# A recommendation tower on eight cores: four whole and eight split tables in place of six and six, and GpSimd writes the last one-hots

## The chip, the cores and the metric

The kernel runs on the 8 cores of one Trainium2 chip. Each core takes 256 of the 2048 samples and runs the same program on them; nothing passes between cores. The time is the device time of the slowest core, in microseconds (us).

The engines are called PE (TensorE, matmuls), DVE (VectorE), ACT (ScalarE), POOL (GpSimd) and SP (SyncE, which only issues transfers here).

## What is computed

For each sample there are 26 rows out of 26 embedding tables (128 columns) and one dense row. All pairs of the 27 rows are multiplied (dot products), and these 351 numbers with the dense row go through three layers.

```python
e = jnp.stack([tbl_0[ids[:, 0]], tbl_1[ids[:, 1]], ..., tbl_25[ids[:, 25]]], axis=1)
combined = jnp.concatenate([dense_features[:, None, :], e], axis=1)
interactions = jnp.einsum('bfd,bgd->bfg', combined, combined)
iu, ju = jnp.triu_indices(27, k=1)
h = jnp.concatenate([interactions[:, iu, ju].reshape(z.shape[0], -1), dense_features], axis=1)
h = jnp.maximum(h @ W_top1 + b_top1, 0.0)     # 479 x 512
h = jnp.maximum(h @ W_top2 + b_top2, 0.0)     # 512 x 256
y = h @ W_top3                                # 256 x 1
```

Twelve tables have 1000 rows; the other fourteen have 1250 to 125000.

## The kernel before, in words

**Two ways to fetch a row.** The 14 large tables are gathered: POOL issues 28 indirect DMAs (14 tables, two halves of 128 samples), each of which brings one row to each partition; PE transposes them in groups of four or three, the step `("rows", h, k)` (group k of half h). The 12 small tables are "selected" on PE without a gather, the step `("select", x)`: the whole table lies in SBUF in 8 chunks of 128 rows, and for each chunk a one-hot matrix (128 rows by 256 samples) is the moving operand, so that the 8 products added in PSUM are the wanted rows, already transposed.

**One-hots.** DVE writes them (`write_one_hot`, step `("one_hot", n)`): it compares the ids of a couple of tables (tables 2n and 2n+1, 2 x 256 samples, spread to all partitions in `ids_all`) with a partition's row number. A couple has 8 chunks of 512 columns. Couples 0 to 2 are written in two instructions of 256 columns a chunk (`FINE`), the others in one of 512. They lie in a ring of `OH` = 25 slots, so a slot is used again when the couple in it has been selected (`table_selected`).

**Whole and split tables.** Tables 0 to 5 (`WHOLE` = 6) are used as fp32 matmuls, of which each leaves two records in the trace (16 a table). Tables 6 to 11 are split: ACT rounds a table to its high part (`high_table`, step `("high", x)`), DVE subtracts to get the low part (`low_table`, step `("low", x)`), and PE multiplies each chunk by high and by low (16 matmuls a table as well, each a single pass). The parts lie in rings of `RING` = 3 tables; a high table waits until the table three before it has been selected.

**Transfers.** SP issues them in a fixed order: ids, the whole tables one by one, then the split tables in couples of 1 MB into `STAGES` = 3 buffers, and, once the whole tables have been selected, the weights of the first two layers into the same memory (`shared`).

**Order of the work.** Four lists at the top of the file, written by hand, set the order on PE, ACT and DVE (`PE_ORDER`, `ACT_ORDER`, `DVE_ORDER`); POOL has its own loop of gathers, each behind a pause: a memset of an idle tile of 192 columns and a wait for it. An engine works strictly in its order, so a step that waits holds back all behind it. The rows found go from PSUM to `features` by ACT (`("selected", n)` for a couple, `("rows", h, k)` for a group) through three PSUM banks in turn, and a later step on PE waits until ACT has emptied its bank.

**After the selection.** When the rows of half 0 and all selected rows are there, PE makes the gram matrices of half 0 (`("gram", 0)`, 128 small matmuls), transposes the last two groups of half 1, makes those of half 1, and the layers follow, half by half. Rows (1,2) and (1,3) are needed only for gram 1.

## Time and profile before

| what | us |
|---|---|
| median of 3 runs (77.67 to 78.48) | 77.76 |
| the profiled execution, slowest core | 76.82 |
| span of the slowest core (7) in it, first to last instruction | 75.0 |
| spans of the other cores | 72.9 to 74.7 |

The time of a run is some 1.8 us more than the slowest core's span, which is what lies around the program. The profile is one execution, 0.9 us below the median of the runs. "Records" are instructions in the trace; a matmul's record is longer than its distance from the next one, since matmuls overlap. An idle time stands in brackets behind the first instruction after it, with what ended it; "issue" means that the profile shows nothing that it waited for.

### The profile page before, as it was taken

The page shows a single profiled execution, that of the slowest core. Times are in us where ns is not written, and L with a number is a line of the kernel's source. Part 1 is how long each engine was busy: PE and PEld are TensorE (multiplying, and loading weights), DVE is VectorE, ACT ScalarE, POOL GpSimd, SP SyncE. Part 2 cuts the span into 40 slices and gives each one's busy share as a digit, 9 for nine tenths or more (in the row PEclk, how much of TensorE's full clock was granted, in tenths as well). Part 3 has the DMA queues.
Part 4 walks back from the last instruction along what each step waited for, and adds up shares of the span by engine and source line. Part 5 has one row for each costly group of instructions (what it writes and reads, how often), then busy time and mean ns, then how long its engine had stood idle before and what let it go on. Part 6 is the DMA issues. An engine that isn't in the chain of part 4 may idle for free.

```text
span 75.0 us, 1498 instructions; the slowest of 8 cores (72.9 to 75.0 us)
## 1 busy us (share of the span) xinstructions
PE 63.6 (85%) x594; PEld 55.4 (74%) x594; DVE 49.0 (65%) x112; ACT 24.0 (32%) x57; POOL 38.8 (52%) x62
## 2 busy tenths in 40 slices
PE   0294999999997999989999993699599699789990
PEld 0122788888885889879999992689498599689750
DVE  0499999999999999999823600002997999100111
ACT  2396000000008907173568511300540224332110
POOL 4288878887888888888888788700000000000000
PEclk9999999999999999999999999999999999999999
DMA  0669999999999962103999221110000000000000
GB/s 5 36 131 330 341 286 304 273 312 304 310 365 354 358 248 61 35 0 49 234 354 347 64 66 39 44 35 0 0 9 0 0 9 0 4 0 0 0 0 1
DMA packets 4485, 9.95 MB, mean 133 GB/s; under 512 B 1079, under 2 KB 1848, under 8 KB 4478
## 3 DMA queue, kind: packets, MB, share of 16 engines
q1 hardware_dynamic: 3570, 8.01, 33.8%
q0 software_dynamic: 896, 1.84, 9.5%
q8 instruction: 4, 0.07, 0.4%
q14 instruction: 3, 0.02, 0.1%
q10 hardware_dynamic: 12, 0.01, 0.1%
HBM read 9.86 MB, written 0.00 MB: 131 GB/s over the span
## 4 chain that ended last, share of the span: by engine, by line
PE 57%; DMA 23%; SPq 6%; issue 5%; ACT 5%; DVE 1%
PE ps L344 25%; DMA staging<-in_select 23%; PE ps L361 11%; PE ps L385 10%; PE ps L394 5%; SPq L245 3%; PE ps L318 3%; ACT features L448 2%; ACT table_hi L442 1%; ACT shared L480 1%; PE ps L403 1%; PE ps L372 1%; ACT features L455 1%; SPq L257 1%; SPq L242 1%
## 5 line engine op out<-in xcount | busy, mean ns | idle before, releaser
L288 POOL DMA_INDIRECT rows_sb<-in_tbl,ids_sb x28 | 28.8, 1028 | 9.1 <-POOL idle L286 4.6
L539 DVE TENSOR_SCALAR one_hot<-ids_all,row_number 128x256 fp32r<-128x256 int32 (+1 forms) x72 | 28.1, 465 | 0.0
L344 PE MATMUL ps<-one_hot,shared 128*128 128x256 f32 x96 | 24.1, 412 | 1.5 <-ACT ids_all L434 1.0
L344 PEld LDWEIGHTS ps<-one_hot,shared 128*128 128x128 f32 x96 | 19.7, 209 | 5.8 <-ACT ids_all L434 1.9
L551 DVE STREAM_TRANSPOSE pairs<-ps 32x544 f32<-32x544 f32 (+1 forms) x16 | 9.8, 613 | 10.0 <-PE ps L361 9.6
L344 PE MATMUL ps<-one_hot,table_hi 128*128 128x256 f32 x48 | 12.0, 290 | 0.3 <-ACT features L448 0.3
L442 ACT CAST table_hi<-staging 128x1024 fp32r<-128x1024 f32 x6 | 6.3, 1049 | 17.4 <-DMA staging<-in_select 16.0
L344 PE MATMUL ps<-one_hot,table_lo 128*128 128x256 f32 x48 | 11.7, 282 | 0.0
L361 PE MATMUL ps<-features 128*64 128x52 f32 x256 | 8.6, 223 | 2.9 <-issue 1.9
L361 PEld LDWEIGHTS ps<-features 128*64 128x64 f32 x256 | 8.1, 138 | 3.5 <-issue 2.5
L344 PEld LDWEIGHTS ps<-one_hot,table_hi 128*128 128x128 f32 x48 | 9.2, 191 | 0.5 <-ACT features L448 0.5
L524 DVE TENSOR_TENSOR table_lo<-staging,table_hi 128x1024 fp32r<-128x1024 f32 x6 | 7.2, 1230 | 3.1 <-ACT table_hi L442 3.1
L286 POOL MEMSET idle<- 128x192 f32 x27 | 9.2, 342 | 0.0
L344 PEld LDWEIGHTS ps<-one_hot,table_lo 128*128 128x128 f32 x48 | 9.2, 191 | 0.0
L385 PE MATMUL ps<-shared 128*128 128x128 f32 (+1 forms) x64 | 7.6, 277 | 1.4 <-ACT shared L480 1.4
L385 PEld LDWEIGHTS ps<-shared 128*128 128x128 f32 (+1 forms) x64 | 7.3, 191 | 1.9 <-issue 1.9
L455 ACT COPY features<-ps 128x512 f32<-128x512 f32 (+1 forms) x8 | 4.6, 587 | 10.7 <-PE ps L318 10.7
L306 PE MATMUL ps<-select_rows_h,identity_h 6*128 6x512 f16 x6 | 2.7, 624 | 3.2 <-DVE select_rows_h L574 3.2
L448 ACT COPY features<-ps 128x512 f32<-128x512 f32 x6 | 3.7, 612 | 4.3 <-PE ps L344 4.3
L318 PE MATMUL ps<-identity,rows_sb 128*128 128x128 f32 x30 | 4.5, 274 | 0.0
L486 ACT ACTIVATE shared<-ps 128x128 f32<-128x128 f32 x8 | 2.2, 278 | 6.0 <-PE ps L385 6.0
L569 DVE COPY y_sb<-ps 1x128 f32<-1x128 f32 x2 | 0.6, 278 | 5.4 <-PE ps L403 5.4
(29 smaller groups left out, 28.8 us busy)
## 6 DMA issues: line engine op xcount, KB each, us to landing
staging<-in_select SPq DMA_DIRECT2D x3, 1024.0 KB
shared<-in_select SPq DMA_DIRECT2D x5, 512.0 KB
shared<-in_w SPq DMA_DIRECT2D x1, 1024.0 KB
shared<-in_select SPq DMA_DIRECT2D x2, 256.0 KB
shared<-in_w SPq DMA_DIRECT2D x1, 512.0 KB
rows_sb<-in_tbl,ids_sb POOLq DMA_INDIRECT x28
rows_sb<-in_dense SPq DMA_DIRECT2D x1, 128.0 KB
select_rows<-in_select_ids ACTq DMA_DIRECT2D x1, 12.0 KB
```

What stands on the lines that cost most here:

```text
L286: nc.gpsimd.memset(idle[:, :], 0.0).then_inc(idle_written, 1)
L288: nc.gpsimd.indirect_dma_start(rows_sb[:, h, r, :], None, gather_tables[r - 1], bass.IndirectOffsetOnAxis(ids_sb[:, h, r - 1:r], 0)).then_ ...
L318: last = nc.tensor.transpose(ps[:, bank, (r - first) * P:(r - first + 1) * P], rows_sb[:, h, r, :], identity[:, :])
L344: last = nc.tensor.matmul(ps[:, bank, (x % 2) * BATCH:(x % 2 + 1) * BATCH], part, of, start=(c == 0 and i == 0), stop=(c == chunks_of[x] - ...
L361: last = nc.tensor.matmul(ps[2 * QUADRANT * t:2 * QUADRANT * (t + 1), gram_first[h] + n // PER_BANK, to:to + WIDTH], features[:, q:q + 2, ...
L385: last = nc.tensor.matmul(ps[:, layer_1_bank[h][m], 0:P], w1_sb[0:k, c, m * P:(m + 1) * P], x_sb[0:k, c, columns(h)], start=(c == order[0] ...
L442: nc.scalar.copy(table_hi[:, (x - WHOLE) % RING, 0:chunks_of[x], :].rearrange("p c d -> p (c d)"), staged_table(x)).then_inc(table_hi_read ...
L448: nc.scalar.copy(by_feature[:, ROWS + 2 * n:ROWS + 2 * n + 2, :, :], ps[:, bank, :].rearrange("p (f q j) -> p f q j", f=2, j=2)).then_inc( ...
L455: nc.scalar.copy(by_feature[:, first:end, half_pairs(h), :], ps[:, bank, 0:(end - first) * P].rearrange("p (f q j) -> p f q j", f=end - fi ...
L524: nc.vector.tensor_tensor(table_lo[:, i, 0:n, :].rearrange("p c d -> p (c d)"), staged_table(x), table_hi[:, i, 0:n, :].rearrange("p c d - ...
L539: last = nc.vector.tensor_scalar(to[:, part], ids_all[:, n, part], row_number[kinds.index(k)][:, c:c + 1], None, ALU.is_equal)
L551: nc.vector.transpose(pairs[h][quadrant, first:end, :], products[:, at + first - 1:at + end - 1, :, :]).then_inc(pairs_written, 1)
```

## The change

- `WHOLE` goes from 6 to 4: tables 4 and 5 are split as well. Their couple is loaded in one transfer of 1 MB, and the last couple's load has to wait until a staging buffer is free (`table_split`).
- DVE writes every chunk of one-hots in one instruction of 512 columns, and only those of couples 0 to 4. The ring has 16 slots, and 8 slots of their own follow for couple 5.
- POOL writes the one-hots of couple 5 in 16 instructions of 256 columns (`write_half_chunk`), each in place of a pause (memset and wait) ahead of gathers 3 to 18. Gathers 0 to 2 have no pause, the last nine keep theirs. The first write waits until the ids of couple 5 are spread and the row numbers are there.
- The three lists have a new order. On PE the groups of rows move behind other tables, and rows (1,1) stand behind table 11 and no longer ahead of it.
- `shared` is smaller; the weights wait for four selected tables in place of six.

```diff
-WHOLE = 6
+WHOLE = 4
+POOL_FROM = 3
...
 DVE_ORDER = [
-    ("one_hot", 0), ("one_hot", 1), ("one_hot", 2), ("one_hot", 3), ("one_hot", 4), ("low", 6), ("low", 7),
-    ("low", 8), ("one_hot", 5), ("low", 9), ("low", 10), ("low", 11), ("pairs", 0), ("pack", 0),
+    ("one_hot", 0), ("one_hot", 1), ("one_hot", 2), ("low", 4), ("low", 5), ("low", 6), ("one_hot", 3), ("low", 7),
+    ("one_hot", 4), ("low", 8), ("low", 9), ("low", 10), ("low", 11), ("pairs", 0), ("pack", 0),
...
-    FINE = 3
-    OH = 25
+    OH = 16
+    POOL_COUPLE = COUPLES - 1
+    POOL_WRITES = 2 * chunks_of[2 * POOL_COUPLE]
...
+    def slot(n, c):
+
+        return OH + c if n == POOL_COUPLE else (one_hot_at[n] + c) % OH
...
-        one_hot = sb("one_hot", [P, OH, 2, BATCH], fp32r)
+        one_hot = sb("one_hot", [P, OH + CH, 2, BATCH], fp32r)
...
+            def write_half_chunk(i):
+                c, t = i // 2, i % 2
+                if i == 0:
+                    pool.wait_ge(row_number_ready, len(kinds))
+                    pool.wait_ge(ids_ready, POOL_COUPLE + 1)
+                k = chunks_of[2 * POOL_COUPLE]
+                nc.gpsimd.tensor_scalar(one_hot[:, slot(POOL_COUPLE, c), t, :],
+                                        ids_all[:, POOL_COUPLE, t * BATCH:(t + 1) * BATCH],
+                                        row_number[kinds.index(k)][:, c:c + 1], None, ALU.is_equal
+                                        ).then_inc(one_hot_by_pool, 1)
...
-                        if (h, r) != (0, 1):
+                        n = GATHERED * h + r - 1
+                        if POOL_FROM <= n < POOL_FROM + POOL_WRITES:
+                            write_half_chunk(n - POOL_FROM)
+                        elif n >= POOL_FROM:
                             nc.gpsimd.memset(idle[:, :], 0.0).then_inc(idle_written, 1)
-                            pool.wait_ge(idle_written, GATHERED * h + r - 1)
+                            pool.wait_ge(idle_written, n - POOL_FROM - POOL_WRITES + 1)
...
-                    if x % 2 == 0:
+                    if n == POOL_COUPLE:
+                        pe.wait_ge(one_hot_by_pool, 2 * c + x % 2 + 1)
+                    elif x % 2 == 0:
                         pe.wait_ge(one_hot_ready, one_hot_at[n] + c + 1)
...
-                    to = one_hot[:, at % OH, :, :].rearrange("p t b -> p (t b)")
-                    parts = [slice(0, BATCH), slice(BATCH, 2 * BATCH)] if n < FINE else [slice(0, 2 * BATCH)]
-                    for part in parts:
-                        last = nc.vector.tensor_scalar(to[:, part], ids_all[:, n, part],
-                                                       row_number[kinds.index(k)][:, c:c + 1], None, ALU.is_equal)
-                    last.then_inc(one_hot_ready, 1)
+                    nc.vector.tensor_scalar(one_hot[:, slot(n, c), :, :].rearrange("p t b -> p (t b)"), ids_all[:, n, :],
+                                            row_number[kinds.index(k)][:, c:c + 1], None, ALU.is_equal
+                                            ).then_inc(one_hot_ready, 1)
```

How this moves the work on DVE, from the first one-hots to the last low table, before (TENSOR_SCALAR is a one-hot, TENSOR_TENSOR a low table; `128x256` is half a chunk, `128x512` a chunk):

```order
L539 TENSOR_SCALAR one_hot<-ids_all,row_number 128x256 x48
L539 TENSOR_SCALAR one_hot<-ids_all,row_number 128x512 x16
L524 TENSOR_TENSOR table_lo<-staging,table_hi 128x1024 x3
L539 TENSOR_SCALAR one_hot<-ids_all,row_number 128x512 x8
L524 TENSOR_TENSOR table_lo<-staging,table_hi 128x1024 x3
```

and now:

```order
L562 TENSOR_SCALAR one_hot<-ids_all,row_number 128x512 x24
L550 TENSOR_TENSOR table_lo<-staging,table_hi 128x1024 x3
L562 TENSOR_SCALAR one_hot<-ids_all,row_number 128x512 x8
L550 TENSOR_TENSOR table_lo<-staging,table_hi 128x1024
L562 TENSOR_SCALAR one_hot<-ids_all,row_number 128x512 x8
L550 TENSOR_TENSOR table_lo<-staging,table_hi 128x1024 x4
```

Two low tables have come in, eight chunks of one-hots have gone, and the one-hots of couples 3 and 4 (the groups of eight) stand between low tables 6, 7 and 8.

On POOL the loop of gathers, before, from the first gather:

```order
L288 DMA rows_sb<-in_tbl,ids_sb 128x128
L286 MEMSET idle 128x192
L288 DMA rows_sb<-in_tbl,ids_sb 128x128
L286 MEMSET idle 128x192
L288 DMA rows_sb<-in_tbl,ids_sb 128x128
L286 MEMSET idle 128x192
```

and now:

```order
L312 DMA rows_sb<-in_tbl,ids_sb 128x128 x3
L297 TENSOR_SCALAR one_hot<-ids_all,row_number 128x256
L312 DMA rows_sb<-in_tbl,ids_sb 128x128
L297 TENSOR_SCALAR one_hot<-ids_all,row_number 128x256
L312 DMA rows_sb<-in_tbl,ids_sb 128x128
L297 TENSOR_SCALAR one_hot<-ids_all,row_number 128x256
```

The writes stand where the pauses were; sixteen of them are followed by the nine pauses that stay.

## Rows read from the trace of the kernel before

**Rows 1.** The page, part 1: busy us of each engine (share of the span) and instructions
```profile
PE 63.6 (85%) x594; PEld 55.4 (74%) x594; DVE 49.0 (65%) x112; ACT 24.0 (32%) x57; POOL 38.8 (52%) x62
```

**Rows 2.** Core 7, chain that ended last: start us, us, what ended the wait there
```profile
28.20 0.44 PE ps L318 x4
28.63 3.47 PE ps L344 x16
...
34.94 0.33 PE ps L318 x3
35.27 3.83 PE ps L344 x32
...
45.73 1.89 issue
47.62 1.41 PE ps L361 x40
```

**Rows 3.** Core 7, timeline of ACT: start us, us, what [idle before <-releaser]
```profile
22.87 1.05 ACT L442 CAST table_hi<-staging 128x1024 fp32r<-128x1024 f32 x1 [15.96 <-DMA staging<-in_select]
23.82 0.60 ACT L448 COPY features<-ps 128x512 f32<-128x512 f32 x1
```

**Rows 4.** Core 7, PE by windows: us, busy (records), granted clock, DMA share, GB/s
```profile
6.97:12.15 5.18, 5.18 (x12) 1.00 1.02 318
12.15:19.92 7.77, 7.77 (x37) 1.00 1.00 303
```

**Rows 5.** Core 7, timeline of DVE
```profile
4.72 23.60 DVE L539 TENSOR_SCALAR one_hot<-ids_all,row_number 128x256 fp32r<-128x256 int32 x64
28.25 3.48 DVE L524 TENSOR_TENSOR table_lo<-staging,table_hi 128x1024 fp32r<-128x1024 f32 x3
31.64 4.49 DVE L539 TENSOR_SCALAR one_hot<-ids_all,row_number 128x512 fp32r<-128x512 int32 x8
```

**Rows 6.** Core 7, timeline of POOL
```profile
1.11 0.29 POOL L279 TENSOR_SCALAR_AFFINE_SELECT identity<-identity 128x128 f32<-128x128 f32 x1
...
8.02 0.96 POOL L288 DMA_INDIRECT rows_sb<-in_tbl,ids_sb  x1 [0.27 <-POOL idle L286]
...
21.42 0.44 POOL L286 MEMSET idle<- 128x192 f32 x1
...
28.79 1.49 POOL L288 DMA_INDIRECT rows_sb<-in_tbl,ids_sb  x1 [0.27 <-POOL idle L286]
...
30.82 1.73 POOL L288 DMA_INDIRECT rows_sb<-in_tbl,ids_sb  x1 [0.27 <-POOL idle L286]
...
34.93 0.95 POOL L288 DMA_INDIRECT rows_sb<-in_tbl,ids_sb  x1 [0.27 <-POOL idle L286]
...
41.11 0.27 POOL L286 MEMSET idle<- 128x192 f32 x1
...
47.62 0.95 POOL L288 DMA_INDIRECT rows_sb<-in_tbl,ids_sb  x1 [0.27 <-issue]
```

**Rows 7.** Core 1, timeline of PE at rows (1,3)
```profile
51.39 0.55 PE L318 MATMUL ps<-identity,rows_sb 128*128 128x128 f32 x3 [1.60 <-DMA rows_sb<-in_tbl,ids_sb]
```

**Rows 8.** Core 0, timeline of PE at gram 0
```profile
46.38 4.05 PE L361 MATMUL ps<-features 128*64 128x52 f32 x128 [0.72 <-issue]
```

**Rows 9.** Core 4, timeline of PE in gram 0
```profile
47.94 0.36 PE L361 MATMUL ps<-features 128*64 128x52 f32 x5 [0.36 <-issue]
48.70 0.39 PE L361 MATMUL ps<-features 128*64 128x52 f32 x6 [0.41 <-issue]
49.46 2.13 PE L361 MATMUL ps<-features 128*64 128x52 f32 x63 [0.36 <-issue]
```

**Rows 10.** Core 3, timeline of PE at table 4
```profile
24.75 3.72 PE L344 MATMUL ps<-one_hot,shared 128*128 128x256 f32 x16 [2.54 <-ACT features L448]
```

More of the change, by code:

```diff
@@ L11 @@
 SCALAR_PACKS = 6
-WHOLE = 6
+WHOLE = 4
+POOL_FROM = 3
 PE_ORDER = [
-    ("spread", 0), ("select", 0), ("select", 1), ("select", 2), ("rows", 0, 0), ("select", 3), ("select", 4),
-    ("rows", 0, 1), ("select", 5), ("rows", 0, 2), ("select", 6), ("rows", 0, 3), ("select", 7), ("select", 8),
-    ("rows", 1, 0), ("select", 9), ("select", 10), ("rows", 1, 1), ("select", 11), ("gram", 0), ("rows", 1, 2),
+    ("spread", 0), ("select", 0), ("select", 1), ("select", 2), ("rows", 0, 0), ("select", 3), ("rows", 0, 1),
+    ("select", 4), ("select", 5), ("rows", 0, 2), ("select", 6), ("select", 7), ("rows", 0, 3), ("select", 8),
+    ("select", 9), ("rows", 1, 0), ("select", 10), ("select", 11), ("rows", 1, 1), ("gram", 0), ("rows", 1, 2),
     ("rows", 1, 3), ("gram", 1), ("turn", 0), ("layer_1", 0), ("layer_2", 0),
@@ L22 @@
     ("ids", 0), ("ids", 1), ("ids", 2), ("ids", 3), ("ids", 4), ("ids", 5),
-    ("high", 6), ("selected", 0), ("high", 7), ("rows", 0, 0), ("selected", 1), ("rows", 0, 1),
-    ("high", 8), ("selected", 2), ("rows", 0, 2), ("dense", 0), ("high", 9), ("rows", 0, 3), ("selected", 3),
-    ("high", 10), ("rows", 1, 0), ("dense", 1), ("high", 11), ("selected", 4), ("rows", 1, 1),
-    ("selected", 5), ("rows", 1, 2), ("rows", 1, 3), ("pack", 0), ("x", 0),
+    ("high", 4), ("high", 5), ("selected", 0), ("high", 6), ("rows", 0, 0), ("selected", 1), ("rows", 0, 1),
+    ("high", 7), ("selected", 2), ("high", 8), ("rows", 0, 2), ("dense", 0), ("high", 9), ("selected", 3),
+    ("high", 10), ("rows", 0, 3), ("high", 11), ("selected", 4), ("rows", 1, 0), ("dense", 1), ("selected", 5),
+    ("rows", 1, 1), ("rows", 1, 2), ("rows", 1, 3), ("pack", 0), ("x", 0),
     ("relu_1", 0), ("pack", 1), ("x", 1), ("relu_2", 0), ("relu_1", 1), ("relu_2", 1)]
 DVE_ORDER = [
-    ("one_hot", 0), ("one_hot", 1), ("one_hot", 2), ("one_hot", 3), ("one_hot", 4), ("low", 6), ("low", 7),
-    ("low", 8), ("one_hot", 5), ("low", 9), ("low", 10), ("low", 11), ("pairs", 0), ("pack", 0),
+    ("one_hot", 0), ("one_hot", 1), ("one_hot", 2), ("low", 4), ("low", 5), ("low", 6), ("one_hot", 3), ("low", 7),
+    ("one_hot", 4), ("low", 8), ("low", 9), ("low", 10), ("low", 11), ("pairs", 0), ("pack", 0),
     ("pairs", 1), ("pack", 1), ("relu_2", 0), ("result", 0), ("relu_2", 1), ("result", 1)]
@@ L147, in dlrm_tower @@
         row_number = [sb(f"row_number{k}", [P, k], fp32) for k in kinds]
-        one_hot = sb("one_hot", [P, OH, 2, BATCH], fp32r)
-        shared = sb("shared", [P, WHOLE * 8 * D], fp32)
-        table_whole = shared[:, :].rearrange("p (x c d) -> p x c d", x=WHOLE, d=D)
+        one_hot = sb("one_hot", [P, OH + CH, 2, BATCH], fp32r)
+        LATE = KC * (HID1 + BATCH) + M1 * HID2 + HALVES * (M1 + M2) * P
+        shared = sb("shared", [P, max(WHOLE * CH * D, LATE)], fp32)
+        table_whole = shared[:, 0:WHOLE * CH * D].rearrange("p (x c d) -> p x c d", x=WHOLE, d=D)
         places = [0]
@@ L158, in late @@
             places.append(places[-1] + n)
-            assert places[-1] <= WHOLE * 8 * D
+            assert places[-1] <= max(WHOLE * CH * D, LATE)
             return shared[:, places[-2]:places[-1]]
@@ L193, in dlrm_tower @@
         one_hot_ready = sem("one_hot_ready")
+        one_hot_by_pool = sem("one_hot_by_pool")
+        row_number_ready = sem("row_number_ready")
         table_selected = sem("table_selected")
@@ L576, in _ @@
             for i in range(len(kinds)):
-                last = nc.vector.tensor_copy(row_number[i][:, :], row_number_i[i][:, :])
+                nc.vector.tensor_copy(row_number[i][:, :], row_number_i[i][:, :]).then_inc(row_number_ready, 1)
             nc.vector.memset(features[:, :, F:SLOTS_F, :], 0.0)
```

2 lines of the change are left out of this document (1 added, 1 removed).

## The prediction

> **What bounds the kernel now.** I read the busy shares first [rows 1]: PE 85% of the span, VectorE (DVE) 65%, POOL 52%. A share of a span that has several stages says little, so the chain that ended last comes next [rows 2]. It has three parts. Up to 22.87 us it is transfers: couple 3 of the tables, the first that is split, lands, and ScalarE (ACT), which had waited 15.96 us for it [rows 3], can make its high part. From about 24.5 to 45.73 us it is PE, table after table: two whole tables, then six split ones. Last come the gram matrices and the layers. The change touches the first two parts. The remainder, from gram 0 to the end, keeps its code.
>
> What a table costs PE is read from the chain [rows 2]: a whole table is 3.47 us (16 records), two split ones are 3.83 us (32 records), so 1.92 each. At the start PE is slower: 12 records in 5.18 us, then 37 in 7.77 [rows 4], though the granted clock is shown as 1.00 in both. 0.43 us against 0.21 us a record is the ratio of TensorE's two levels, 1.2 and 2.4 GHz. Nothing in the change touches that stretch: three whole tables still come first.
>
> DVE and POOL are next to the bound. DVE has no idle time from 4.72 to 36.1 us [rows 5]: a chunk of one-hots costs 2 x 0.3 us in halves of 256 columns (48 instructions are what is left of 23.60 us after 16 of 0.56) and 0.56 us in 512 columns (4.49 / 8); a low table costs 1.16 us (3.48 / 3). POOL's last gather starts at 47.62 us [rows 6], and on core 1 PE waits 1.60 us for its rows, until 51.39 us [rows 7].
>
> **The change part by part.**
> *Tables 4 and 5 split.* On PE this takes away 2 x (3.47 - 1.92) = 3.1 us. It adds two high tables on ACT (1.05 us each), which was idle for 15.96 us before 22.87 [rows 3], so they are free; and two low tables on DVE, 2 x 1.16 = 2.3 us. Their transfer keeps the same place in SP's queue. The load of couple 5 is now behind a wait for low 5 (about 23.5 us), with the small constants and both weight loads queued behind it; the loads of couples 3 and 4 are still in flight then, so I price it at nothing; if it were late, low 10 would wait, and it has about 8 us of cover.
>
> *DVE in 512 columns, couple 5 to POOL.* DVE saves 24 x 0.05 = 1.2 us and then 8 x 0.56 = 4.5 us. With the added lows, it has 3.4 us less work. But the ring of one-hots falls from 25 slots to 16, so couple 2's first one must wait until table 1 is done on PE. Table 1 ends near 16.4 us (three tables end at 12.15 + 7.77 = 19.92, less one of 3.47 [rows 2, 4]); DVE would be there at 4.72 + 16 x 0.56 = 13.7. DVE loses up to 2.7 us, which costs the path nothing: one-hots 2 end at 20.9, lows 4 and 5 at 23.2, and low 6 can't begin before ACT has made high 6, at 22.87 + 1.05 = 23.9.
>
> *From there there are two races, and the slower decides.* PE: after high 6 ACT copies rows (0,0) and then couple 1, whose PSUM bank table 4 needs (0.60 us by its record, 0.5 to the next start [rows 3]), and table 4 starts at 25.0. Tables 4 to 7 are 4 x 1.92 and two groups of transposed rows 0.44 + 0.33 [rows 2], so PE stands before table 8 at 33.4 us. DVE: low 6 ends at 25.1, one-hots 3 at 29.6, low 7 at 30.7, one-hots 4 at 35.2, low 8 at 36.4. PE must have low 8 to start table 8, since the table has both parts added chunk by chunk. So PE waits 3.0 us. The 3.1 us that splitting saves return here as a wait; DVE is the bound from 23.9 to 36.4. Then tables 8 to 11 and rows (1,0), 4 x 1.92 + 0.44 = 8.1 us, lead to 44.5, against 45.5 for the same point before (the 45.73 of the chain less the tail of the last matmul). That is 1.0 us gained. The rows (1,1) now stand behind table 11, where PE was waiting anyway for the last copy (the 1.89 us of "issue" [rows 2]); so they cost nothing more.
>
> *POOL's writes, unknown.* No row shows such a write. From below: a memset of 192 columns takes 0.27 us [rows 6] and reads nothing. From above: the affine select, which reads and writes 128 columns, takes 0.29 us [rows 6], so twice that, 0.58, for 256; and nothing excludes a slower one, up to the 0.95 us of a gather. I take 0.45 us, between the nearest rows. That the engines get in one another's way is visible: the memset takes 0.27 us when DVE is idle and 0.44 when it writes 512 columns, and a gather takes 0.95 us alone but 1.49 and 1.73 while low tables run [rows 5, 6]. As a write can stand in front of low 6 and of low 7, I charge each with half a write, 0.2 us: 0.4 us. Bounds: 0, and 1.0 us if each also slows the one-hots between.
> The Trainium skill (SBUF — State Buffer, SBUF: two separate sides) has a GpSimd instruction and a DVE one with two SBUF inputs exclude each other for a whole instruction; the gathers at 1.49 and 1.73 us agree, and by it each of the two lows could be late by a full write, 0.9 us in sum instead of 0.4, for a forecast of 77.7.
> The Trainium skill (GPSIMD Engine Reference, Engine selection) calls GpSimd roughly line-rate with one input and about half VectorE's speed with two; at 2.6 cycles an element and 1.2 GHz (its Elementwise section) my estimate would be 0.55 us for a write, and this speaks against the change, as the third rival shows; no row here shows it.
>
> *POOL's own end.* The first three gathers lose their pauses; rows (0,0), their only reader, are asked for at 19.9 us, so this is worth nothing. Before, 16 gathers took from 8.02 to 34.93 us, 1.68 each [rows 6]. Now the first write can start when the last ids are spread, about 6.9 us, and 16 rounds of 0.95 + 0.45 + 0.2 (waiting on DVE as the memset does) are 25.6 us; lows 4 to 7 stretch gathers by about 0.5 each, 2.0. So gather 19 starts near 35.1, as before; the later lows add about 1 us, and the last gather starts near 48.7 in place of 47.62. It is needed after gram 0. On the slowest core, whose gram 0 would start at 47.62 - 0.6 = 47.0 and end some 4.4 us on, this just fits; on quicker cores it makes a wait, but only up to the slowest one's time.
>
> **Sum.** -1.0 + 0.4 = -0.6 us. The profiled execution took 76.82 us with a span of 75.0; it would be 76.2. The median of the runs is 77.76, 0.9 above it, so 77.2 us. A measurement tells about 1% (0.78 us) from no change.
>
> **The rivals.**
> 1. *The writes are short and harmless, and the slowest core loses its stall too.* The full 1.0 us comes, and more: core 7 is idle for 1.89 us ahead of gram 0 and core 0 for 0.72 [rows 2, 8], and core 4 stops three times inside gram 0, 1.13 us in sum [rows 9], for no reason that the profile names. If the new rhythm spares one of these, 77.76 - 1.5 = 76.3. For it: other cores don't have them. Against: the instructions are the same in number. 25%, about 76.5.
> 2. *DVE is late by a full write at each low, or the tail pins the time.* All gain goes: 77.8. 13%.
> 3. *Slower: POOL becomes the bound.* Place: rows (1,3), before gram 1. Price: 16 writes are in a row on the gathers' queue, so each 0.1 us of a write adds 1.6 us to the last gather. It decides from about 0.5 us a write; at 0.58, twice the affine select, it is 16 x 0.13 = 2.1 us later than at 0.45, of which some 1.7 shows past what just fits: 77.2 + 1.7 = 78.9; at 0.65 it is 80. For it: core 1 waits there already. Against: the memset's pace. 22%.
> 4. *Slower: PE doesn't come back at full pace from the 3 us pause.* At the start it had 5.18 us at half pace, a loss of half of it, 2.6 us [rows 4]; on a core without a stall 1 us of this is hidden, so 77.2 + 1.6 to 2.6. On core 3 PE paused 2.54 us before 24.75 and then took 3.72 us for a table, full pace [rows 10]; the new pause is longer than any here. 10%, 79.2.
>
> **How the numbers follow.** The forecast (DVE the bound, -0.6 us) has 30%. Faster by over 1%: the first rival and a quarter of the forecast, 0.32. Slower by over 1%: the third and fourth, 0.32. Within 1%: 0.36. The range runs from 76.3 (first rival's full size) to 79.9 (a write of 0.65 us). The forecast's own range is 76.8 to 77.7.
>
> **What would show it.** Right: a PE wait of about 3 us before table 8, released by low 8; no such wait before tables 5 to 7; a DVE stall of up to 2.7 us before one-hots 2; POOL's writes at 0.4 to 0.5 us; the last gather starting at 48 to 49 us. Wrong: writes of over 0.55 us with a PE wait before rows (1,3); records of 0.21 us in place of 0.12 us spacing after table 8 starts; or low 8 done by 35 us, which would mean that DVE's one-hots run faster than 0.56 us once the memsets are gone.

## The result, and the profile after

The changed kernel takes 90.5 us (median of 4 runs, 90.20 to 92.05) where the kernel before takes 77.72 in the same comparison (76.76 to 78.48): a ratio of 1.168, 95% interval 1.153 to 1.183. The forecast was 77.2 us with a range of 76.3 to 79.9. It was wrong by 13 us, and the range was wrong too. All eight cores are slower: spans of 85.6 to 88.4 us against 72.9 to 75.0. In some runs the cores of one die are slower at a lower granted clock; ratios and intervals leave these out, medians and ranges do not.

The page of the changed kernel, part 1 and the row of the granted clock from part 2, the two rows of the chain from part 4 and POOL's two groups from part 5:

```profile
PE 68.5 (78%) x594; PEld 59.8 (68%) x594; DVE 44.5 (50%) x82; ACT 26.3 (30%) x59; POOL 54.1 (61%) x60
...
PEclk9999999999999955589999999555555999999999
...
POOL 49%; PE 33%; issue 9%; DMA 5%; ACT 1%; DVE 1%
POOL rows_sb L312 27%; POOL one_hot L297 22%; PE ps L387 15%; PE ps L411 9%; PE ps L420 4%; DMA rows_sb<-in_tbl,ids_sb 3%; PE ps L342 3%; DMA ids_sb<-in_ids 2%; ACT shared L506 1%; PE ps L429 1%; PE ps L398 1%; POOL idle L310 1%; DVE shared L587 0%; DVE y_sb L592 0%
...
L312 POOL DMA_INDIRECT rows_sb<-in_tbl,ids_sb x28 | 31.6, 1128 | 7.3 <-issue 5.0
...
L297 POOL TENSOR_SCALAR one_hot<-ids_all,row_number 128x256 fp32r<-128x256 int32 x16 | 19.2, 1203 | 0.6
```

Before, POOL was busy 38.8 us [rows 1] and none of the chain's rows was POOL's [rows 2]. Now it has 54.1 us, and half the chain is POOL: gathers 27% and writes 22%. A write takes 1.20 us on average, where the prediction had taken 0.45. The fives in the clock's row are stretches at 1.2 GHz in place of 2.4, and they lie behind two of PE's idle times.

The chain that ended last on core 7, the core of [rows 2] (start us, us, what):

```profile
6.80 1.42 POOL one_hot L297
8.39 1.03 POOL rows_sb L312
...
60.96 2.44 DMA rows_sb<-in_tbl,ids_sb
63.45 0.89 PE ps L342 x3
64.34 0.62 issue
64.96 6.39 PE ps L387 x128
```

From the ids' arrival to 60.96 us the chain is POOL's queue alone: write, gather, write, gather, then nine gathers with their old pauses. Then the last rows land, PE transposes them, ACT copies them, and gram 1 starts at 64.96. Neither the transfers of the tables nor PE's tables nor DVE is in it, and these were the bound in [rows 2].

POOL's timeline on core 0, answering to [rows 6]:

```profile
14.11 0.95 POOL L297 TENSOR_SCALAR one_hot<-ids_all,row_number 128x256 fp32r<-128x256 int32 x1
...
16.30 1.04 POOL L297 TENSOR_SCALAR one_hot<-ids_all,row_number 128x256 fp32r<-128x256 int32 x1
...
20.86 2.04 POOL L297 TENSOR_SCALAR one_hot<-ids_all,row_number 128x256 fp32r<-128x256 int32 x1
23.08 1.92 POOL L312 DMA_INDIRECT rows_sb<-in_tbl,ids_sb  x1 [0.17 <-issue]
...
48.02 1.03 POOL L312 DMA_INDIRECT rows_sb<-in_tbl,ids_sb  x1 [0.17 <-issue]
...
61.57 0.95 POOL L312 DMA_INDIRECT rows_sb<-in_tbl,ids_sb  x1 [0.27 <-issue]
```

and DVE's on the same core, answering to [rows 5]:

```profile
4.33 7.74 DVE L562 TENSOR_SCALAR one_hot<-ids_all,row_number 128x512 fp32r<-128x512 int32 x16
15.35 4.55 DVE L562 TENSOR_SCALAR one_hot<-ids_all,row_number 128x512 fp32r<-128x512 int32 x8 [3.28 <-PE ps L370]
19.83 2.36 DVE L550 TENSOR_TENSOR table_lo<-staging,table_hi 128x1024 fp32r<-128x1024 f32 x2
22.86 1.23 DVE L550 TENSOR_TENSOR table_lo<-staging,table_hi 128x1024 fp32r<-128x1024 f32 x1 [0.67 <-ACT table_hi L468]
...
33.59 1.21 DVE L550 TENSOR_TENSOR table_lo<-staging,table_hi 128x1024 fp32r<-128x1024 f32 x1
39.41 1.56 DVE L550 TENSOR_TENSOR table_lo<-staging,table_hi 128x1024 fp32r<-128x1024 f32 x1 [4.61 <-issue]
```

The two are read side by side. At 14.11 us DVE is idle and the write takes 0.95 us, the price with nothing beside it. At 16.30 DVE writes one-hots and it takes 1.04. At 20.86 DVE has two low tables until 22.19, and it takes 2.04; the gather at 23.08 meets low 6 and takes 1.92. From the first write (6.95 us) to the end of the sixteenth gather behind one (49.05) it is 42.1 us, 2.63 a round, against 1.68 before [rows 6].

PE on core 7, where its waits were long or its clock fell, answering to [rows 2, 7, 8]:

```profile
35.34 1.11 PE L342 MATMUL ps<-identity,rows_sb 128*128 128x128 f32 x4 [5.26 <-DMA rows_sb<-in_tbl,ids_sb]
...
52.98 0.89 PE L342 MATMUL ps<-identity,rows_sb 128*128 128x128 f32 x4 [2.84 <-DMA rows_sb<-in_tbl,ids_sb]
53.80 5.30 PE L387 MATMUL ps<-features 128*64 128x52 f32 x128
...
63.45 0.89 PE L342 MATMUL ps<-identity,rows_sb 128*128 128x128 f32 x3 [3.72 <-DMA rows_sb<-in_tbl,ids_sb]
64.96 6.39 PE L387 MATMUL ps<-features 128*64 128x52 f32 x128 [0.62 <-issue]
```

PE now waits for gathers at rows (0,2), (1,1) and (1,3), 11.8 us in sum. The windows of core 7 show what the clock did in the two grams (us, busy, granted clock, DMA share, GB/s):

```profile
53.80:58.90 5.10, 5.10 (x129) 0.72 0.16 42
64.90:71.30 6.40, 6.34 (x129) 0.58 0.01 3
```

**Where the 13.3 us of core 7 are.** The last gather starts at 60.96 in place of 47.62 us [rows 6]: +13.3. Before, gram 1 came 6.1 us behind that start (53.75, the row below), since PE was still at gram 0; now 4.0 us (64.96 - 60.96): -2.1. Gram 1 takes 6.39 us against 4.36: +2.0. The layers behind it take 16.9 us in both. PE's timeline of the kernel before at gram 1, core 7:

```profile
53.75 4.36 PE L361 MATMUL ps<-features 128*64 128x52 f32 x128 [0.78 <-ACT features L455]
```

So the delay of POOL's queue is as large as the whole difference; a slack that was used up and a slower gram 1 are about equal and opposite.

### The profile page after: what moved, and what is told of

Same layout as the page of the kernel before. It is cut to its first block, busy times and chain, and to the rows that moved or that the text cites. A ratio compares the mean times of both kernels' runs of the same rounds, so it can differ in the third digit from the quotient of the medians.

```text
span 88.4 us, 1472 instructions; the slowest of 8 cores (85.6 to 88.4 us)
## 1 busy us (share of the span) xinstructions
PE 68.5 (78%) x594; PEld 59.8 (68%) x594; DVE 44.5 (50%) x82; ACT 26.3 (30%) x59; POOL 54.1 (61%) x60
## 4 chain that ended last, share of the span: by engine, by line
POOL 49%; PE 33%; issue 9%; DMA 5%; ACT 1%; DVE 1%
POOL rows_sb L312 27%; POOL one_hot L297 22%; PE ps L387 15%; PE ps L411 9%; PE ps L420 4%; DMA rows_sb<-in_tbl,ids_sb 3%; PE ps L342 3%; DMA ids_sb<-in_ids 2%; ACT shared L506 1%; PE ps L429 1%; PE ps L398 1%; POOL idle L310 1%; DVE shared L587 0%; DVE y_sb L592 0%
## 5 line engine op out<-in xcount | busy, mean ns | idle before, releaser
L562 DVE TENSOR_SCALAR one_hot<-ids_all,row_number 128x512 fp32r<-128x512 int32 x40 | 20.9, 595 | 3.3 <-PE ps L370 3.3
L297 POOL TENSOR_SCALAR one_hot<-ids_all,row_number 128x256 fp32r<-128x256 int32 x16 | 19.2, 1203 | 0.6
L370 PE MATMUL ps<-one_hot,table_hi 128*128 128x256 f32 x64 | 17.2, 305 | 0.9 <-ACT features L474 0.9
L370 PE MATMUL ps<-one_hot,shared 128*128 128x256 f32 x64 | 16.8, 428 | 0.0
L370 PE MATMUL ps<-one_hot,table_lo 128*128 128x256 f32 x64 | 16.7, 297 | 0.0
L370 PEld LDWEIGHTS ps<-one_hot,shared 128*128 128x128 f32 x64 | 13.8, 219 | 3.1 <-ACT ids_all L460 0.8
L387 PE MATMUL ps<-features 128*64 128x52 f32 x256 | 13.7, 270 | 2.0 <-issue 1.2
L387 PEld LDWEIGHTS ps<-features 128*64 128x64 f32 x256 | 12.2, 182 | 3.8 <-issue 2.8
L370 PEld LDWEIGHTS ps<-one_hot,table_hi 128*128 128x128 f32 x64 | 13.3, 208 | 1.1 <-ACT features L474 1.1
L468 ACT CAST table_hi<-staging 128x1024 fp32r<-128x1024 f32 x8 | 8.3, 1045 | 17.2 <-DMA staging<-in_select 12.8
L370 PEld LDWEIGHTS ps<-one_hot,table_lo 128*128 128x128 f32 x64 | 13.3, 208 | 0.0
L342 PEld LDWEIGHTS ps<-identity,rows_sb 128*128 128x128 f32 x30 | 4.3, 170 | 11.6 <-DMA rows_sb<-in_tbl,ids_sb 11.3
```

The source lines that it names most:

```text
L297: nc.gpsimd.tensor_scalar(one_hot[:, slot(POOL_COUPLE, c), t, :], ids_all[:, POOL_COUPLE, t * BATCH:(t + 1) * BATCH], row_number[kinds.ind ...
L342: last = nc.tensor.transpose(ps[:, bank, (r - first) * P:(r - first + 1) * P], rows_sb[:, h, r, :], identity[:, :])
L370: last = nc.tensor.matmul(ps[:, bank, (x % 2) * BATCH:(x % 2 + 1) * BATCH], part, of, start=(c == 0 and i == 0), stop=(c == chunks_of[x] - ...
L387: last = nc.tensor.matmul(ps[2 * QUADRANT * t:2 * QUADRANT * (t + 1), gram_first[h] + n // PER_BANK, to:to + WIDTH], features[:, q:q + 2, ...
L468: nc.scalar.copy(table_hi[:, (x - WHOLE) % RING, 0:chunks_of[x], :].rearrange("p c d -> p (c d)"), staged_table(x)).then_inc(table_hi_read ...
L562: nc.vector.tensor_scalar(one_hot[:, slot(n, c), :, :].rearrange("p t b -> p (t b)"), ids_all[:, n, :], row_number[kinds.index(k)][:, c:c ...
```

## The experiments

### Which part of the change costs the time

Theory P: POOL's queue, with 16 writes at 0.95 us and more, carries nearly all of it. Theory S: it is something in the split, the ring of 16 slots, or the clock.

**e2: the kernel before with POOL's writes alone.** Six whole tables and DVE's halves stay; the ring has 17 slots, and couple 5 its own 8.

```diff
-                        if (h, r) != (0, 1):
+                        n = GATHERED * h + r - 1
+                        if POOL_FROM <= n < POOL_FROM + POOL_WRITES:
+                            write_half_chunk(n - POOL_FROM)
+                        elif n >= POOL_FROM:
                             nc.gpsimd.memset(idle[:, :], 0.0).then_inc(idle_written, 1)
...
-    ("low", 8), ("one_hot", 5), ("low", 9), ("low", 10), ("low", 11), ("pairs", 0), ("pack", 0),
+    ("low", 8), ("low", 9), ("low", 10), ("low", 11), ("pairs", 0), ("pack", 0),
```

> The kernel before, with one part of the change: POOL writes couple 5's one-hots ahead of gathers 3 to 18 (a ring of 17 slots and 8 of their own; six whole tables and halves of 256 columns as before). Theory P (POOL's writes of 1.0 to 1.2 us lengthen its queue, and the last gather sets the end): the last gather starts near 60 us in place of 47.6, and the time is 88 to 91 us. Theory S (the split of tables 4 and 5, the ring and the new order cost the time): 77 to 79 us.

Measured: 89.96 us (88.45 to 91.52, 4 runs) beside 77.79, as theory P has it. POOL's group on its slowest core:

```profile
L296 POOL TENSOR_SCALAR one_hot<-ids_all,row_number 128x256 fp32r<-128x256 int32 x16 | 17.8, 1113 | 0.7 <-issue 0.2
```

The last gather starts at 58.9 to 60.6 us on the eight cores. The writes alone make nearly the whole of the loss, 12.2 of the 12.8 us.

**e3: the changed kernel with POOL's writes undone.** DVE writes couple 5 between low 9 and low 10, POOL has its 27 pauses again; the split, the ring of 16 and the orders of the change stay.

```diff
-                        n = GATHERED * h + r - 1
-                        if POOL_FROM <= n < POOL_FROM + POOL_WRITES:
-                            write_half_chunk(n - POOL_FROM)
-                        elif n >= POOL_FROM:
+                        if (h, r) != (0, 1):
                             nc.gpsimd.memset(idle[:, :], 0.0).then_inc(idle_written, 1)
-                            pool.wait_ge(idle_written, n - POOL_FROM - POOL_WRITES + 1)
+                            pool.wait_ge(idle_written, GATHERED * h + r - 1)
...
-    ("one_hot", 4), ("low", 8), ("low", 9), ("low", 10), ("low", 11), ("pairs", 0), ("pack", 0),
+    ("one_hot", 4), ("low", 8), ("low", 9), ("one_hot", 5), ("low", 10), ("low", 11), ("pairs", 0), ("pack", 0),
```

> The changed kernel with POOL's part undone: DVE writes couple 5's one-hots too, between low 9 and low 10, and all 27 pauses are back. Theory P: the last gather starts at 47 to 48 us again; what is left is DVE's chain, one-hots 5 adding 4.5 us to it, so gram 0 at about 48 us and 79 to 80 us in all. Theory S: within 2% of 90.5 us.

Measured: 78.01 us (77.62 to 78.76), ratio to the kernel before 1.011, interval 0.997 to 1.024; better than theory P had it. The loss goes with the writes, as theory P says, and what is left of the change (with couple 5 back on DVE) is worth nothing that can be measured. PE on core 0, at table 8 and gram 0:

```profile
35.83 0.55 PE L365 MATMUL ps<-one_hot,table_hi 128*128 128x256 f32 x1 [2.01 <-issue]
...
46.95 4.05 PE L382 MATMUL ps<-features 128*64 128x52 f32 x128 [0.29 <-issue]
```

and DVE there, whose low 8 is the first of the two:

```profile
24.58 4.49 DVE L557 TENSOR_SCALAR one_hot<-ids_all,row_number 128x512 fp32r<-128x512 int32 x8
29.00 1.20 DVE L545 TENSOR_TENSOR table_lo<-staging,table_hi 128x1024 fp32r<-128x1024 f32 x1
30.12 4.48 DVE L557 TENSOR_SCALAR one_hot<-ids_all,row_number 128x512 fp32r<-128x512 int32 x8
34.53 2.34 DVE L545 TENSOR_TENSOR table_lo<-staging,table_hi 128x1024 fp32r<-128x1024 f32 x2
```

Low 8 ends near 35.7 us, and table 8 starts at 35.83 after 2.01 us. The profile calls this wait "issue", but DVE's row beside it names what was late. This is the race that the prediction worked out, with 36.4 us and 3.0 us. Core 0's windows behind the wait show a second price of it:

```profile
35.80:37.80 2.00, 1.97 (x9) 0.50 0.23 78
37.80:39.80 2.00, 2.00 (x15) 0.71 0.12 33
```

Table 8 runs at half the clock, 9 records in 2 us; by the granted clock the two windows lose 2.0 x 0.50 + 2.0 x 0.29 = 1.6 us. From 39.8 us on it is 1.00 again, and gram 0 at 46.95 has its full pace.

**e9: half the writes.** POOL writes chunks 4 to 7 of couple 5 (8 writes), DVE the other four; 8 pauses come back.

```diff
-    POOL_WRITES = 2 * chunks_of[2 * POOL_COUPLE]
+    FIRST = 4
+    POOL_WRITES = 2 * (chunks_of[2 * POOL_COUPLE] - FIRST)
```

> The changed kernel, in which POOL writes only chunks 4 to 7 of couple 5 (8 writes ahead of gathers 3 to 10), and DVE the other four, between low 9 and low 10. Theory P: each write with its gap costs POOL 1.0 us more than a pause, so 8 less of them bring the last gather from 61 to 53 us, and the time falls by 7 to 8.5 us to 82 to 83.5 us. If POOL's queue were not the cause: 89 to 92 us.

Measured: 84.85 us (84.09 to 85.78, 6 runs), ratio 1.090, interval 1.077 to 1.102. The last gather starts at 52.8 to 56.2 us, on core 0 at 53.1 against 61.57 with 16 writes and 47.6 with none. The time follows the number of writes: 77.8, 84.85, 90.5 for 0, 8 and 16. It lies 1.3 us above the expected range, so POOL's queue is not all of it here: on cores 4 to 7 gram 1 starts 5.4 to 8.1 us behind the last gather, not 4.0, because gram 0 before it took 7.7 to 8.9 us.

### Why a write takes 0.95 us

**e6: POOL reads ids in fp32.** ACT copies couple 5's ids to an fp32 tile for it, in place of int32.

```diff
-                nc.scalar.copy(ids_all[:, n, :], ps[:, n, :])
+                nc.scalar.copy(ids_pool[:, :] if n == POOL_COUPLE else ids_all[:, n, :], ps[:, n, :])
```

> The changed kernel, with couple 5's ids handed to POOL as fp32 (ACT copies them to a tile of their own), so that a write reads fp32 and not int32. If the conversion of int32 makes the write slow: 0.45 us a write in place of 0.95 to 1.04, the last gather near 50 us, 79 to 82 us in all. If the write costs the same for either type: about 1.0 us, and 89 to 91.5 us.

Measured: 91.19 us (90.92 to 91.97), ratio 1.179, interval 1.162 to 1.196; the writes still take 0.945 us alone and 1.045 beside one-hots. Reading integers isn't the price.

**e4: each write as two of 128 columns.**

```diff
-                nc.gpsimd.tensor_scalar(one_hot[:, slot(POOL_COUPLE, c), t, :],
-                                        ids_all[:, POOL_COUPLE, t * BATCH:(t + 1) * BATCH],
+                for part in range(2):
+                    last = nc.gpsimd.tensor_scalar(one_hot[:, slot(POOL_COUPLE, c), t, part * P:(part + 1) * P],
+                                        ids_all[:, POOL_COUPLE, t * BATCH + part * P:t * BATCH + (part + 1) * P],
...
```

> The changed kernel with each of POOL's 16 writes given as two of 128 columns. Theory A, the price goes by columns (3.7 ns each of 256, 0.95 us): each of the two takes 0.48 to 0.6 us, the pair 1.0 to 1.15, and the kernel 90 to 93 us. Theory B, the price is mostly a fixed one for each instruction: each of the two takes 0.8 to 0.95 us, the pair 1.6 to 1.9, and the kernel 98 to 104 us.

Measured: 99.45 us, in one run. POOL on core 3, two of its pairs, the first of them beside a low table of DVE, the second with DVE idle:

```profile
22.11 2.82 POOL L298 TENSOR_SCALAR one_hot<-ids_all,row_number 128x128 fp32r<-128x128 int32 x2
...
50.54 1.21 POOL L298 TENSOR_SCALAR one_hot<-ids_all,row_number 128x128 fp32r<-128x128 int32 x2
```

and the group on core 0:

```profile
L298 POOL TENSOR_SCALAR one_hot<-ids_all,row_number 128x128 fp32r<-128x128 int32 x32 | 28.8, 908 | 0.6
```

The two expectations miss in different ways. With DVE idle a write of 128 columns takes 0.60 us (1.21 / 2) and one of 256 takes 0.95: (0.95 - 0.60) / 128 = 2.7 ns a column, and 0.26 us that each instruction costs whatever its length. Of the 0.95 us some 0.69 go by columns, which is nearer to theory A. But in the kernel an instruction of 128 columns takes 0.91 us on average, since beside DVE's work twice as many instructions lose far more than 0.26 us each, and so the time comes out in theory B's range. What exactly an instruction loses beside a one-hot of DVE wasn't separated.

### What the fallen clock costs

**e7 and e10: matmuls that nothing reads, ahead of PE's waits for gathers.** e7 has 5, 3, 2 and 4 of them before rows (0,2), (1,1), (1,2), (1,3), e10 only the first two groups.

```diff
+                for _ in range(FILL.get((h, k), 0)):
+                    nc.tensor.matmul(ps[:, 3, 0:BANK], identity[:, :], ids_all[:, 0, :].bitcast(fp32),
+                                     start=True, stop=True)
                 pe.wait_ge(gathered[h][k], 16 * (end - max(first, 1)))
```

> The changed kernel, with matmuls that nothing reads in PE's waits for gathered rows: 5 of 512 columns ahead of rows (0,2), 3 ahead of (1,1), 2 and 4 ahead of (1,2) and (1,3). They keep PE's clock from falling. Theory C (the fall of the clock is a part of the loss of its own): gram 0 takes 4 us again in place of 5 to 10, gram 1 4.05 us in place of 5.0 to 6.3, and the time falls by 1 to 2.5 us to 88 to 89.5 us. Theory P alone: POOL's last gather stays near 61 us, and the time stays within 0.5 us of 90.5.

> The changed kernel with matmuls that nothing reads (128x128 by 512 fp32) put on PE ahead of two of its waits for gathers: five before the rows (0,2), a wait of 5.9 us, and three before the rows (1,1), a wait of 3.5 us. They lie wholly inside those waits, and POOL's queue is not touched. Theory C, the fallen clock of PE in the two grams costs time of its own beside POOL's queue: the granted clock stays 1.0 in the grams, gram 0 takes under 5 us, and the time is 86.5 to 88.5 us. Theory Q, POOL's queue alone sets the end and the clock's fall lies beside it: the time stays 90 to 91 us.

Measured: e7 95.57 us (95.21 to 96.77, 6 runs), e10 91.95 us (89.97 to 92.52, 5 runs). e7 falls into two halves. Core 0's windows in its two grams:

```profile
53.00:57.00 4.00, 4.00 (x129) 1.00 0.23 53
64.00:68.00 4.00, 3.83 (x128) 1.00 0.01 4
```

On cores 0 to 3 PE keeps 2.4 GHz, both grams take 4.05 us, gram 1 starts 3.7 to 4.4 us behind the last gather, and the spans are 84.5 to 85.2 us: 1.8 to 3.6 less than the same cores in the changed kernel (86.3 to 88.4). Not all of this is the grams: the last gather starts at 59.6 to 60.3 us on them, against 59.6 to 61.6 in the changed kernel. From its start to the end they take 24.7 to 25.3 us against 26.5 to 26.9, so 1.3 to 2.1 less on each core. On cores 4 to 7 gram 0 takes 9.1 to 11.3 us, in pieces of a few matmuls with idle times of mostly 0.2 to 0.4 us that the profile calls "issue", and the spans are 91.2 to 93.6. There the added matmuls themselves are on the path: on core 7 gram 0 ends at 64.7 us, after the last rows have landed, and the added groups before rows (1,2) and (1,3) then take 3.2 and 3.6 us ahead of gram 1. As a whole e7 is slower than the changed kernel, and its time decides nothing.

e10 leaves POOL's queue and the last waits alone. Core 4's windows in its two grams:

```profile
52.90:56.80 3.90, 3.90 (x129) 1.00 0.21 55
64.30:69.30 5.00, 4.93 (x129) 0.78 0.01 3
```

On cores 4 to 7 gram 0 now has full pace, 4.05 us, and yet the spans are 86.0 to 87.8 against 85.6 to 88.3 in the changed kernel, where it took 5.0 to 6.3: so far gram 0 lies beside the wait for the last gather and costs nothing, as theory Q has it. On cores 0 to 3 it still takes 8.6 to 11.3 us (9.4 to 10.8 in the changed kernel), and then it ends close to the last gather's landing or behind it: gram 1 starts 4.4 to 6.3 us behind that gather's start where 3.7 is the least seen. And gram 1 lies beside nothing; it takes 5.0 to 6.1 us on cores 4 to 7 where it takes 4.05 at 1.00. e10's median lies above both theories, but the two of its runs that count for a comparison, 89.97 and 90.40, lie beside the changed kernel's 90.20 to 90.75, as theory Q has it; theory C's 86.5 to 88.5 was reached by none.

What can be said comes from the cores: the shortest way from the last gather's start to the end is 3.7 + 4.0 + 16.9 = 24.6 us, and the cores of the changed kernel take 0.0 to 2.7 us more, cores 0 to 3 of e7 0.1 to 0.7. Those of the kernel before take 0.9 to 2.8 more, for another reason (PE was late). So slow grams cost up to 2.7 us of a span (core 7, with 88.3), but they don't explain the difference between the kernels. How much of gram 0's 9 to 11 us is the clock and how much the stops wasn't separated.

### The other parts, and kernels that might beat both

**e1: DVE in 512 columns alone**, in the kernel before.

```diff
-    FINE = 3
+    FINE = 0
```

> The kernel before, with DVE writing every chunk of one-hots in one instruction of 512 columns, nothing else. DVE saves 1 to 2.5 us ahead of low 6, which waits in any case behind one-hots 4; PE, which sets the pace there, does not wait for DVE. Both theories: within 0.5 us of the kernel before. If the wide form were a cost or a gain of its own: 1 us or more off.

Measured: 78.82 us (78.12 to 81.44, 6 runs) beside 78.05 (77.11 to 82.44): 0.8 us more, outside the 0.5 that was expected and short of the 1 us that would have spoken for a cost, so these runs can't tell it from nothing. Yet one cost shows in the traces: the pauses take 0.38 us on average on core 0 in place of 0.34, 27 of them make 1.0 us, and the last gather starts at 48.3 to 50.1 us on the eight cores, against 46.4 to 48.2.

**e5: the kernel before without its 27 pauses.** The queue of gathers was as good as the bound already, so this is the obvious way to shorten it.

```diff
-                        if (h, r) != (0, 1):
-                            nc.gpsimd.memset(idle[:, :], 0.0).then_inc(idle_written, 1)
-                            pool.wait_ge(idle_written, GATHERED * h + r - 1)
```

> The kernel before, with the 27 pauses between gathers taken away (no memset, no wait). Theory P (the queue of gathers ends just in time in the kernel before): a gather every 1.35 us as the first three of the changed kernel, the last one starts near 40 us in place of 47.6, PE's wait for rows (1,3) on core 1 goes, and the slowest core gains 0 to 0.7 us. If the pauses protect something (DVE or the gathers themselves): slower by 1 us or more.

Measured: 98.65 us (97.71 to 99.47, 8 runs) beside 78.05. In the profiled execution cores 0 to 3 have spans of 73.0 to 74.3 us with their last gather at 40.6 to 42.4. On cores 4 to 7 the spans are 94.0 to 95.9 us (92.8 to 97.7 in all eight runs, where no core of the kernel before has over 80.6 on the same chip), and PE stands still between single matmuls; PE and POOL on core 5:

```profile
30.31 0.59 PE L341 MATMUL ps<-one_hot,shared 128*128 128x256 f32 x1 [2.33 <-issue]
33.22 0.58 PE L341 MATMUL ps<-one_hot,shared 128*128 128x256 f32 x1 [2.33 <-issue]
```

```profile
31.38 0.94 POOL L285 DMA_INDIRECT rows_sb<-in_tbl,ids_sb  x1 [0.27 <-issue]
32.60 0.94 POOL L285 DMA_INDIRECT rows_sb<-in_tbl,ids_sb  x1 [0.27 <-issue]
```

One matmul each 2.91 us while POOL issues a gather each 1.21 us, and nothing that the profile shows in between. The stops last from about 18 to 44 us, POOL's gathers from 3 to 37. The 0.7 us that theory P hoped for did not come; the other case of the expectation did, with 20 us.

**e13: the pauses short**, 8 columns in place of 192.

```diff
-                            nc.gpsimd.memset(idle[:, :], 0.0).then_inc(idle_written, 1)
+                            nc.gpsimd.memset(idle[:, 0:8], 0.0).then_inc(idle_written, 1)
```

> The kernel before with each of its 27 pauses short: the memset fills 8 columns in place of 192, and POOL still waits for it before the next gather. Run without any pause, cores 4 to 7 stopped PE for 2.33 us between single matmuls and took 94 to 96 us. Theory A, the length of the pause is what keeps PE going: cores 4 to 7 stop again, 85 to 98 us, the more so as the memset now takes under 0.1 us. Theory B, it is the wait of POOL for its own memset between two gathers, whatever its length: no stops on any core, 77.3 to 78.2 us, with the last gather 3 to 6 us earlier than 47.6.

Measured: 90.27 us (85.77 to 91.32, 6 runs). PE on core 3, and one of POOL's pauses there:

```profile
27.42 0.59 PE L344 MATMUL ps<-one_hot,shared 128*128 128x256 f32 x2 [0.58 <-issue]
37.79 1.09 PE L318 MATMUL ps<-identity,rows_sb 128*128 128x128 f32 x4 [9.78 <-ACT features L448]
```

```profile
28.79 0.12 POOL L286 MEMSET idle<- 128x8 f32 x1
```

ACT and DVE there:

```profile
37.05 0.60 ACT L448 COPY features<-ps 128x512 f32<-128x512 f32 x1 [9.01 <-remote]
```

```profile
37.05 2.86 DVE L539 TENSOR_SCALAR one_hot<-ids_all,row_number 128x512 fp32r<-128x512 int32 x7 [14.48 <-remote]
```

Core 3 is the slowest in all six runs, with 84.0 to 89.5 us; the other seven have 71.7 to 82.2. Neither theory is right as it stood: the wait by itself isn't enough (core 3), and most cores get along with 0.12 us. Nor is it PE alone that stops: here PE waits for a copy of ACT, and ACT and DVE both start again at 37.05 us, after idle times that the profile puts down to "remote", while POOL issues a gather each 1.34 us. The stops come with gathers that follow one another closely, and on some cores only. e5 and e13 ran on different chips, so how much of their difference is the pause isn't separated. What the stops are can't be read from the profile.

**e8: three edits together**: the kernel before without pauses, with 512 columns, and with rows (1,1) behind table 11.

> The kernel before, with no pauses, 512 columns on DVE, and rows (1,1) behind table 11 as in the changed kernel, so that they fill PE's wait ahead of gram 0. Theory P: 0.44 us for the rows and up to 0.7 for the gathers, 76.6 to 77.4 us. A rival: the end is pinned by stops inside gram 0, and it stays at 77.8.

Measured: 84.16 us (81.34 to 97.63, 8 runs). The 76.6 to 77.4 did not come: cores 0 to 3 have spans of 71.0 to 76.5 us, cores 4 to 7 up to 95.8. In the profiled execution the long row of stops of e5 isn't there, but on core 7 (80.3 us) ACT stands for 7.43 us and PE for 4.52 ahead of gram 0, while POOL issues gathers each 1.21 us. That this is e5's cause again is likely and not shown.

**e12: rows (1,1) behind table 11 alone**, pauses kept.

```diff
-    ("rows", 1, 0), ("select", 9), ("select", 10), ("rows", 1, 1), ("select", 11), ("gram", 0), ("rows", 1, 2),
+    ("rows", 1, 0), ("select", 9), ("select", 10), ("select", 11), ("rows", 1, 1), ("gram", 0), ("rows", 1, 2),
```

> The kernel before, its pauses and its ring kept, with one move alone: on PE and on ACT the rows (1,1) stand behind table 11 in place of ahead of it. Theory: before, PE ends table 11 only after the rows (1,1), and gram 0 waits for both; the rows are not what gram 0 needs. If PE waits for that gather ahead of table 11, table 11 and gram 0 come forward by that wait, some 0.4 us, but the end hangs on gram 1, so 77.3 to 78.1 beside 77.8 for the kernel before, ratio 0.995 to 1.0. Rival: the wait only changes its place, since the end hangs on POOL's last gather as well (47.6 us): same time, ratio 1.000, within 0.002.

Measured: 77.68 us (76.38 to 78.49, 6 runs) beside 78.07 (76.70 to 78.73, 11 runs): 0.4 us, as the theory has it and less than these runs can tell. No kernel here is measurably faster than the one before.

## Why the prediction was wrong, step by step

**The step that failed: "I take 0.45 us, between the nearest rows".** It is the price of a POOL write, and with nothing beside it a write takes 0.95 us, the far end of the three bounds given (0.27, 0.58, 0.95). In the kernel it takes 1.20 us on average. That the memset and the affine select are the nearest rows was a wrong choice: the first reads nothing, and the second takes 0.29 us for 128 columns where the comparison takes 0.60 (e4). The sum of the sixteen rounds, predicted 25.6 + 2.0 = 27.6 us, was 42.1 on core 0. Of the 14.5 us between them 16 x (1.20 - 0.45) = 12.0 are the writes, the other 2.5 the gathers and gaps around them. The last gather then starts at 61.57 us, where 48.7 was predicted.

**The mechanism was in the prediction, as its third rival**, with 22%: POOL becomes the bound at rows (1,3), and each 0.1 us of a write adds 1.6 us to the last gather. With 1.20 us in its formula it gives 77.2 + 12.0 - 0.4 = 88.8 us; 90.5 were measured, and the queue was confirmed by e2, e3 and e9. What failed was again the size: it was worked out for 0.58 and 0.65 us. The prediction's own upper bound, 0.95, would have put 16 x 0.5 - 0.4 = 7.6 us on the time, 84.8. The range ended at 79.9, with a write of 0.65 us; the bound of 0.95 was written down and never multiplied by 16.

**Against that rival stood "the memset's pace".** This was the one argument for a cheap write, and no argument at all for an instruction that reads. From the Trainium skill (GPSIMD Engine Reference, 3.1 Elementwise) the prediction had an estimate of 0.55 us for 256 columns; the trace differs, with 0.95 us. The section's 2.6 cycles an element, which it puts down to two inputs, are 2.2 ns a column at 1.2 GHz as an estimate, near to the 2.7 ns that e4 gives for this instruction with one; it is mostly the 0.26 us for each instruction, and all that DVE does beside it, that the estimate left out. The other figure that the prediction took from the Trainium skill (GPSIMD Engine Reference, 4.1 Engine selection), roughly line-rate with one input, differs from the runs: POOL takes 2.7 ns a column, DVE 1.1 (0.56 us / 512).

**The contention was charged to the wrong engine.** The prediction charged DVE's low tables with half a write each. Lows 6 and 8 took 1.21 to 1.23 us on core 0, no more than before (1.23 on average on core 7; the 1.16 of [rows 5] is the distance from one to the next), and one took 1.56, so DVE loses little; POOL's write took 2.04 and its gather 1.92 us beside them, where each is about 1.0 otherwise. The Trainium skill (SBUF — State Buffer, SBUF: two separate sides) has the two exclude each other for a whole instruction, and the trace agrees. It shows more: the write ends 0.7 us after the last low table of those that follow one another, whether one or two are left. On core 4 both begin with it:

```profile
20.68 2.36 DVE L550 TENSOR_TENSOR table_lo<-staging,table_hi 128x1024 fp32r<-128x1024 f32 x2 [1.97 <-ACT table_hi L468]
```

```profile
20.75 3.02 POOL L297 TENSOR_SCALAR one_hot<-ids_all,row_number 128x256 fp32r<-128x256 int32 x1
```

The low tables end at 23.04 us and the write at 23.77; on core 0 it is 22.19 and 22.90. The 0.7 us are what e4 gives for the columns of a write. On whom the wait falls had decided the sign of it here, since POOL was the bound and DVE wasn't.

**Splitting tables 4 and 5 "takes away 3.1 us" and gives it back to DVE.** Right in the mechanism and near in the size, as e3 shows, where POOL's queue doesn't hide it: low 8 ends at 35.7 (36.4 predicted), and PE waits 2.0 us (3.0). The predicted gain of 1.0 us doesn't show in e3's time, 1.011 with an interval from 0.997 to 1.024; but there DVE writes couple 5 as well, and the fallen clock behind the wait takes 1.6 us, so e3 is no clean test of it. In the changed kernel the wait before table 8 isn't there at all: PE waits 5.0 to 8.3 us before rows (0,2), for a gather, and by the end of table 7 behind them low 8 is done (34.80 us on core 0). The prediction named "low 8 done by 35" as a sign that it was wrong about DVE's pace. The sign came on core 0 alone of the two cores shown here; on core 7, whose rows the prediction used, low 8 is done at 36.1 us. And most of the 1.6 us of core 0 isn't the pace: low 6 began at 22.86 us in place of 23.9, and from there low 8 was done in 11.9 us where 12.5 were predicted. The chunks of couples 3 and 4 took 0.54 us each there (0.58 for couple 4 on core 7); only the first sixteen took 0.48 (7.74 / 16), against 0.54 in e3 with the memsets.

**DVE's stall, "up to 2.7 us, which costs the path nothing".** 3.28 us on core 0, and it costs nothing: DVE is ready for low 6 at 22.19, and its high part comes at 22.86.

**Rival 4, the clock.** Place and mechanism were right where POOL's queue doesn't hide them: in e3 table 8 follows the wait at 0.50 granted clock, and costs PE 1.6 us, where the rival had 2.6. e3's time can't show it: a gain of 1.0 us less 1.6 lies inside its interval. In the changed kernel other waits, for gathers, are followed by stretches at 0.50: on core 7 gram 1 came behind a wait of 3.7 us and took 2.0 us more than before. But on cores 4 and 6 the wait was 2.5 to 2.6 us, and gram 1 took its 4.05. Neither the rival nor the sum had gathers that PE waits for so long.

**DVE in 512 columns, rows (1,1) behind table 11, the late load of couple 5** were priced at nothing or next to it. e12 agrees for the second. For the first, e1 can't tell 0.8 us from nothing, and the 1.0 us that it puts on POOL's queue was no term of the sum, though the memset's 0.44 us beside 512 columns stood in the prediction. For the third, low 10 on core 0 waits for ACT's high part and not for a transfer that the profile names; it was not tried by itself.

## What to carry to other kernels

Before work is moved into an engine's queue, count how often it stands there, and multiply the upper bound of its unknown price by that count: here 16 x 0.5 us. If the product is larger than the expected gain of the whole change, the bound is the forecast's range. And a pause in a queue isn't always free room: it was 0.54 us a round with its gaps, and a write that looked as if it fitted in it took 1.0 to 3.0.
